# First loads issued behind two waits, the value columns rounded one step later, and two GpSimd steps exchanged

## The chip, the cores and the metric

The kernel runs on the 8 cores of one Trainium2 chip. All cores run the same program, each on a quarter of the rows of one of two sequences. The metric is the device time of the slowest core in microseconds (us). The median before is 401.81 us (three runs, 401.77 to 402.06).

## The reference, cut to what matters

The network adds four blocks to a stream x of shape (2, 2048, 256), each fed by a layer norm: causal attention with 16 heads of 16, a mixture of experts, a gated block, and the mixture again. The change touches only what stands ahead of the attention:

```python
qkv = sn_dense(batch, W_qkv, u_qkv, sigma_qkv)      # batch = layernorm(x)
# sn_dense: v = W @ u / |W @ u| ; u2 = W.T @ v / |W.T @ v|
#           sigma = v . W . u2  ; x @ (sigma_param / sigma * W)
att = softmax(mask(q @ k.T * hd**-0.5))
x = x + sn_dense(att @ v, W_proj, u_proj, sigma_proj)
```

Products of float32 are made as three products of a rounded high part and a remainder (the low part). So every operand of TensorE is rounded once by ScalarE or another engine, and the remainder is formed by VectorE or GpSimd.

## The kernel before, in words

A core owns 512 query rows and needs all 2048 key rows. The opening goes over a list of five inputs, `SEQ = ("q", 0, 1, 2, 3)`: the core's own rows, then four chunks of 512 key rows. The text calls the loads of these five inputs x0 to x4, and the loads of the query, key and value columns of W_qkv (256 columns each) w0, w1 and w2.

Every engine runs its own list of instructions in the written order and waits on semaphores. For input n the steps are:

- SyncE (SP) issues the loads. `load_x(n)` fills one of three 512 KB buffers, `load_w(n)` 256 KB of columns. After x3 come the two vectors u, spread over 128 partitions (`ub`), and four pieces of W_proj (`wp_raw`). x4 uses the buffer of x1 again and waits until input 1 has been transposed.
- VectorE makes the row statistics (`statistics(n)`, L1316 to L1325). It waits for the load in its own order: `statistics(0)`, `statistics(1)`, `split_low(0)`, `statistics(2)`, then in the loop over n: `keys_low(n, 0)`, `split_low(n+1)`, `keys_low(n, 1)`, `statistics(n+3)`.
- GpSimd (POOL) raises the variance to the power -1/2 (`inverse_std(n)`, L628 and L632), and forms the remainders of the weight columns (`projection_low(n)`, L651). It also makes the products of W_qkv and W_proj with u (`prod`, L673 and L676), which ScalarE sums in `sig_sums` (L779, L782) after the loop's fourth input.
- ScalarE (ACT) normalises the rows (`normalise(n)`, L771), rounds the transposed rows (`split_high(n)`, L750), the weight columns (`projection_high(n)`, L788) and the projected keys (`kst`, L812).
- TensorE (PE) transposes the normalised rows (L977), projects them in two halves of 128 columns (`project(n, m)`, L957 to L959), and makes the values and the first score blocks (L1076) between them.

VectorE then forms the rest of the transposed rows (`split_low(n)`, L1339) and of the keys (`keys_low(n, m)`, L1344); SP stores the split keys and reads them back in another layout. Two more transfers matter. ScalarE's queue issues `kp<-key_rows` (L795): one row of 8 KB copied eight times into each of two partitions, 128 KB in all. After the opening, groups of scores are made (L1099 is the first line of the main loop), then values, projection, experts. From there on TensorE is busy nearly without a pause.

Of the kernel before, what the change touches and what calls it, by code (L numbers as in the profile page):

```python
# [225 lines left out]
def build(nc, xk_in, xq_in, krow_in, live_in, wqkv_in, uqkv_in, sqkv_in, wproj_in, uproj_in, sproj_in,  # L226
# [11 lines left out]
    with ctx:  # L238
# [3 lines left out]
        def sem(name):  # L242
            return ctx.enter_context(nc.semaphore(name))
# [167 lines left out]
        s_x = [sem(f"s_x{n}") for n in range(NSEQ)]  # L411
# [52 lines left out]
        def src_tiles(n):  # L464
            if n < NSEQ:
                t = x if SEQ[n] == "q" else xs[xs_of[n]]
                return [t[:, i, :] for i in range(TPC)]
            return [x[:, HT * half_of[n] + i, :] for i in range(HT)]

        @block.sync  # L470
        def _(sp):
            xk_v = xk_in.rearrange("(c t p) d -> c p t d", t=TPC, p=P)

            def load_x(n):
                if SEQ[n] == "q":
                    sp.dma_start(x[:, :, :], xq_in.rearrange("(t p) d -> p t d", p=P)).then_inc(s_x[n], 16)
                else:
                    sp.dma_start(xs[xs_of[n]][:, :, :], xk_v[SEQ[n]]).then_inc(s_x[n], 16)
# [3 lines left out]
            def load_w(n):  # L482
                cols = slice(n * D, (n + 1) * D)
                sp.dma_start(wq[:, :, cols], wq_v[:, :, cols]).then_inc(s_w[n], 16)
# [2 lines left out]
            load_w(0)  # L487
            load_x(1)
            load_w(1)
            load_w(2)  # L490
            load_x(2)
            load_x(3)
            sp.dma_start(ub[:, 0:3 * D], uqkv_in[None, :].to_broadcast([P, 3 * D])).then_inc(s_u, 16)
            sp.dma_start(ub[:, 3 * D:4 * D], uproj_in[None, :].to_broadcast([P, D])).then_inc(s_u, 16)
            wp_v = wproj_in.rearrange("(g h d) n -> h d g n", h=HPG, d=HD)
# [116 lines left out]
        def _(pool):  # L612
# [12 lines left out]
            def inverse_std(n):  # L625
                pool.wait_ge(s_var, n + 1)
                tiles = len(src_tiles(n))
                pool.tensor_tensor(rstd[:, n, 0:tiles], vare[:, n, 0:tiles], mhalf[:, 0:tiles], ALU.pow).then_inc(s_rstd, 1)  # L628
                if n < NSEQ:

                    pool.wait_ge(s_rstd, n + 1)
                    pool.tensor_tensor(nshift[:, n, :], nmean[:, n, :], rstd[:, n, :], ALU.mult).then_inc(s_shift, 1)  # L632
# [15 lines left out]
            def projection_low(n, done):  # L648
# [20 lines left out]
            pool.tensor_tensor(counts, counts, live[:, 0:1].to_broadcast([P, H]), ALU.mult).then_inc(s_vones, 1)  # L669
            inverse_std(3)  # L670

            pool.wait_ge(s_u, 6 * 16)
            pool.tensor_tensor(prod[:, 0:KC * 3 * D].rearrange("p (k n) -> p k n", k=KC), wq[:, :, :],  # L673
                               ub[:, None, 0:3 * D].to_broadcast([P, KC, 3 * D]), ALU.mult).then_inc(s_prod, 1)
            inverse_std(4)
            pool.tensor_tensor(prod[:, KC * 3 * D:].rearrange("p (k n) -> p k n", k=NG), wp_raw[:, :, :],  # L676
                               ub[:, None, 3 * D:4 * D].to_broadcast([P, NG, D]), ALU.mult).then_inc(s_prod, 1)

# [61 lines left out]
        def _(act):  # L740
            def split_high(n):
                act.wait_ge(s_tr, n + 1)
                if n >= XTR and n < NSEQ:

                    act.wait_ge(s_k, (n - XTR + 1) * KC)
                    if SEQ[n - XTR] != "q":
                        act.wait_ge(s_vp, 2 * SEQ[n - XTR] + 2)
                to, frm = (xt[n % XTR][0], tr[:, :, :]) if n < NSEQ else (
                    xtf[half_of[n]][0], trf[:, :].rearrange("p (k t) -> p k t", k=KC))
                act.activation(to[:, :, :], frm, ACT.Copy).then_inc(s_xhi, 1)  # L750
# [9 lines left out]
            def values_out(i, half):  # L760
                if i + half == 0:
                    act.wait_ge(s_vones, 3)
                act.wait_ge(s_vp, 2 * i + half + 1)
                j = TPC * i + 2 * half
                act.activation(vt[:, j:j + 2, 0:H * VW].rearrange("p j (h w) -> p j h w", w=VW)[:, :, :, 0:HD],
                               pv.rearrange("p (j h w) -> p j h w", j=2, w=HD), ACT.Copy).then_inc(s_ve, 1)

            def normalise(n):
                act.wait_ge(s_shift, n + 1)
                for t, s in enumerate(src_tiles(n)):  # L770
                    act.activation(norm_of[n][:, t, :], s, ACT.Identity, scale=rstd[:, n, t:t + 1],  # L771
                                   bias=nshift[:, n, t:t + 1]).then_inc(s_xna, 1)

            def sig_sums():

                act.wait_ge(s_prod, 2)
                for k in range(KC):
                    cols = prod[:, k * 3 * D:(k + 1) * 3 * D]
                    act.activation(cols, cols, ACT.Copy, accum_out=vr[:, k:k + 1])  # L779
                for k in range(NG):  # L780
                    cols = prod[:, KC * 3 * D + k * D:KC * 3 * D + (k + 1) * D]
                    i = act.activation(cols, cols, ACT.Copy, accum_out=vr[:, KC + k:KC + k + 1])  # L782
                i.then_inc(s_sig, 1)

            def projection_high(n):
                act.wait_ge(s_w[n], 16)
                cols = slice(n * D, (n + 1) * D)
                act.activation(wq_hi[:, :, cols], wq[:, :, cols], ACT.Copy).then_inc(s_whi, 1)  # L788
# [9 lines left out]
            split_high(0)  # L798
            projection_high(1)
            normalise(1)  # L800
            projection_high(2)
            for n in range(NSEQ):
                for m in range(KC):
                    act.wait_ge(s_k, n * KC + m + 1)
                    i = n * KC + m
                    if i >= KST:

                        act.wait_ge(s_kst[i % KST], i // KST * 16)
                        last_n, last_m = divmod(i - KST, KC)
                        if last_m == 0 and SEQ[last_n] != "q":  # L810
                            act.wait_ge(s_kl[SEQ[last_n]], 2 * len(K_PARTS) * 16)
                    act.activation(kst[i % KST][:, 0, :], pk[m], ACT.Copy).then_inc(s_khi, 1)  # L812
                    if m == 0 and n + 1 < NSEQ:
                        split_high(n + 1)
                    if m == 1 and n + 2 < NSEQ:
                        normalise(n + 2)
                    if n >= 1 and SEQ[n - 1] != "q":
                        values_out(SEQ[n - 1], m)
                if n == NSEQ - 2:
                    sig_sums()  # L820
# [33 lines left out]
            act.wait_ge(s_sig, 16)  # L854
            for k in range(NSTEP):
                g, j, _, end = STEPS[k]
                w0, _ = step_cols(k)
                if k >= PRING:
# [907 lines left out]
```

## Time and profile before

| | |
|---|---|
| median of three runs | 401.81 us |
| the profiled execution's own time | 400.7 us |
| span from first to last instruction, slowest core (7) | 399.0 us |
| spans of the eight cores | 397.1 to 399.0 us |
| busy share TensorE, VectorE, ScalarE, GpSimd | 93%, 67%, 56%, 38% |

The page is read from the slices first: one row per engine, 40 slices of 10 us each, a digit being the busy tenths.

```profile
PE   0569899999999999999999999999999999999996
DVE  2366756798988989927336787586956769475443
PEclk9989999779999999999999999999999999999999
DMA  7856648369812002012036000000000000000000
```

TensorE is not full in the first ten slices only. A time in this document is counted from the span's start. The last row but one is the clock granted to TensorE, in tenths of full speed.

### The profile page before, as it was taken

The numbers are of one execution on the slowest core, as the hardware profiler recorded it, in microseconds if no ns is written. First come the engines' busy times: TensorE is split into PE (matmuls) and PEld (weight loads), VectorE is DVE, ScalarE is ACT, GpSimd is POOL, SyncE is SP. The second block draws the span as 40 slices with busy tenths as digits, with TensorE's granted clock in tenths as the row PEclk, the third lists the DMA queues.
The fourth block names the chain that finished last, engine by engine and source line by source line (L and its number), as shares of the span: only waits on it lengthen the run. The fifth ranks groups of instructions, "written<-read, shape, count | busy, mean of one in ns | idle before, by whom it ended". The sixth has DMA issues, their size and how long they took to land.

```text
span 399.0 us, 7494 instructions; the slowest of 8 cores (397.1 to 399.0 us)
## 1 busy us (share of the span) xinstructions
PE 369.4 (93%) x2778; PEld 300.1 (75%) x2778; DVE 269.2 (67%) x659; ACT 223.3 (56%) x391; POOL 152.0 (38%) x219
## 2 busy tenths in 40 slices
PE   0569899999999999999999999999999999999996
PEld 0357777765464555554479999999999999999996
DVE  2366756798988989927336787586956769475443
ACT  1747545257767777768866763635345463553331
POOL 6547034054523553462157492031332314323231
PEclk9989999779999999999999999999999999999999
DMA  7856648369812002012036000000000000000000
GB/s 164 200 183 197 226 139 180 71 161 230 164 40 81 1 3 81 2 51 110 0 95 240 0 2 2 0 2 2 1 2 2 0 2 1 2 2 26 2 2 26
DMA packets 14203, 26.89 MB, mean 67 GB/s; under 512 B 3293, under 2 KB 7752, under 8 KB 13768
## 3 DMA queue, kind: packets, MB, share of 16 engines
q1 hardware_dynamic: 13558, 26.24, 23.9%
q8 instruction: 22, 0.36, 0.4%
q10 hardware_dynamic: 610, 0.18, 0.3%
q14 instruction: 13, 0.11, 0.1%
HBM read 19.01 MB, written 5.78 MB: 62 GB/s over the span
## 4 chain that ended last, share of the span: by engine, by line
PE 71%; DVE 13%; ACT 6%; DMA 4%; issue 3%; SPq 1%; POOL 0%; ACTq 0%; DVEq 0%
PE ps L957 8%; PE ps L958 8%; PE ps L959 8%; PE bank L1076 8%; PE bank L1119 6%; PE bank L957 5%; PE ps L1096 5%; PE bank L959 5%; PE bank L958 5%; DMA xs<-xk_in 4%; PE ps L1099 4%; DVE part L1417 3%; PE bank L1122 2%; DVE hf L1663 1%; ACT pr L863 1%
## 5 line engine op out<-in xcount | busy, mean ns | idle before, releaser
L957 PE MATMUL ps<-xtf,whi 128*128 128x256 f32 x320 | 91.2, 285 | 1.4 <-DVE hf L1663 1.4
L958 PE MATMUL ps<-xtf,whi 128*128 128x256 f32 x320 | 90.5, 283 | 0.0
L959 PE MATMUL ps<-xtf,w_lo 128*128 128x256 f32 x320 | 90.5, 283 | 0.0
L737 POOL TENSOR_TENSOR hh<-hf,hh 128x512 fp32r<-128x512 f32 x30 | 39.4, 1313 | 105.7 <-ACT hh L933 105.7
L1076 PE MATMUL bank<-kp,qp 97*128 97x512 f32 x144 | 59.9, 450 | 3.2 <-DVE part L1417 1.8
L957 PEld LDWEIGHTS ps<-xtf,whi 128*128 128x128 f32 x320 | 61.2, 191 | 2.1 <-POOL w_lo L637 1.0
L933 ACT ACTIVATE hh<-hf 128x512 fp32r<-128x512 f32 x40 | 25.3, 632 | 66.7 <-DVE hf L1663 66.6
L958 PEld LDWEIGHTS ps<-xtf,whi 128*128 128x128 f32 x320 | 61.2, 191 | 0.0
L959 PEld LDWEIGHTS ps<-xtf,w_lo 128*128 128x128 f32 x320 | 61.2, 191 | 0.0
L1417 DVE TENSOR_REDUCE part<-bank 128x1 f32<-128x512 f32 x84 | 53.4, 684 | 6.7 <-PE bank L1076 6.5
L1663 DVE SCALAR_TENSOR_TENSOR hf<-ps,b,sil 128x256 f32<-128x256 f32 x80 | 34.9, 478 | 33.7 <-PE ps L959 20.6
L868 ACT ACTIVATE pr<-ps,exp_scale 128x1024 f32<-128x1024 f32 (+7 forms) x48 | 42.0, 925 | 16.5 <-PE ps L1099 16.4
L637 POOL TENSOR_TENSOR w_lo<-w_raw,whi 128x256 fp32r<-128x256 f32 x60 | 45.0, 772 | 5.4 <-ACT whi L758 5.2
L863 ACT ACTIVATE pr<-ps,exp_scale 128x1024 f32<-128x1024 f32 (+7 forms) x48 | 38.0, 802 | 14.9 <-PE ps L1096 14.1
L957 PE MATMUL bank<-whi,hh 128*128 128x256 f32 x160 | 45.9, 287 | 0.0
L1076 PEld LDWEIGHTS bank<-kp,qp 97*128 97x128 f32 x144 | 27.6, 200 | 23.7 <-DVE part L1417 13.8
L958 PE MATMUL bank<-w_lo,hh 128*128 128x256 f32 x160 | 45.3, 283 | 0.0
L959 PE MATMUL bank<-whi,hh 128*128 128x256 f32 x160 | 45.2, 283 | 0.0
L1583 DVE SCALAR_TENSOR_TENSOR x<-bank,gate,x 128x256 f32<-128x256 f32 x80 | 34.8, 476 | 14.8 <-PE bank L959 14.8
L704 POOL TENSOR_SCALAR_AFFINE_SELECT pr<-pr 128x128 f32<-128x128 f32 x64 | 20.9, 330 | 62.3 <-ACT pr L868 38.3
L1414 DVE CUSTOM_DVE_ANT_0 bank<-bank,mask_max 128x512 f32<-128x512 f32 x60 | 40.4, 712 | 4.4 <-PE bank L1076 4.2
L923 ACT ACTIVATE sil<-ps,b 128x256 f32<-128x256 f32 x80 | 33.3, 468 | 17.0 <-PE ps L959 16.9
(222 smaller groups left out, 696.8 us busy)
## 6 DMA issues: line engine op xcount, KB each, us to landing
w_raw<-wffn_in SPq DMA_DIRECT2D x10, 768.0 KB, 8.4
k_split<-kst SPq DMA_DIRECT2D x8, 512.0 KB, 3.6
kp<-k_split SPq DMA_DIRECT2D x6, 512.0 KB, 15.1
xs<-xk_in SPq DMA_DIRECT2D x4, 512.0 KB, 13.9
qp<-q_split SPq DMA_DIRECT2D x24, 64.0 KB, 3.9
kp<-kst SPq DMA_DIRECT2D x24, 64.0 KB, 2.1
kp<-k_split SPq DMA_DIRECT2D x3, 384.0 KB, 7.3
q_split<-kst SPq DMA_DIRECT2D x2, 512.0 KB, 3.2
```

The costliest lines, as they stand in the source:

```text
L637: pool.tensor_tensor(piece_of(wlo, wd_lo, piece), piece_of(wraw, wd_raw, piece), piece_of(whi, wd_hi, piece).bitcast(f32), ALU.subtract).t ...
L737: pool.tensor_tensor(hh[u % HRING][1][:, :, :], hf[u % 2][:, :, :], hh[u % HRING][0][:, :, :].bitcast(f32), ALU.subtract).then_inc(s_hlo, 1)
L863: act.activation(pr[k % PRING][:, :, w0:end], both[:, :, w0 - end + MINW:MINW], ACT.Exp, scale=exp_scale[:, 0:1]).then_inc(s_ex2, 2)
L868: act.activation(pr[k % PRING][:, 2 * r:2 * r + 2, w0:CH], ps2[r][:, :, w0:CH], ACT.Exp, scale=exp_scale[:, 0:1]).then_inc(s_ex2, 1)
L957: pe.matmul(out_ap, lh, rh, start=start, stop=False)
L958: pe.matmul(out_ap, lh, rl, start=False, stop=False)
L959: return pe.matmul(out_ap, ll, rh, start=False, stop=stop)
L1076: pe.matmul(psum[:, :], qp[g % RING][0:MROW, query_place(h), s * P:(s + 1) * P], kp[0:MROW, (HPG * g + h) // 2, c * CH:(c + 1) * CH], star ...
L1414: dve.tensor_tensor_reduce(out=ring[i % RING][:, :], in0=ring[i % RING][:, :], in1=mask_max[:, :], scale=1.0, scalar=-3e38, op0=ALU.add, o ...
L1417: dve.tensor_reduce(part[g % 2][:, h, s, c:c + 1], ring[i % RING][:, :], AX.X, ALU.max).then_inc(s_mx, 1)
L1583: i = dve.scalar_tensor_tensor(xs_, py[u % 2][:, t * D:(t + 1) * D], gate[ph % 2][:, t, e:e + 1], xs_, ALU.mult, ALU.add)
L1663: i = dve.scalar_tensor_tensor(hf[u % 2][:, k, :], ps2[u % 2][:, 1, k * HALF:(k + 1) * HALF], b13[:, 1, KC * e + k:KC * e + k + 1], sil[u ...
```

## The change

The order of the first loads changes: x2 is issued ahead of w2. SP then waits until x1 has landed before it issues x3 and w2, and until x2 has landed before it issues the two u and W_proj. ScalarE rounds the value columns (w2) inside the loop, after the rounding of input 1's transposed rows, rather than ahead of the loop. GpSimd makes the last input's power before the long product with u, rather than after it.

```diff
--- before.py
+++ after.py
@@ -487,9 +487,12 @@
             load_w(0)
             load_x(1)
             load_w(1)
+            load_x(2)
+
+            sp.wait_ge(s_x[1], 16)
+            load_x(3)
             load_w(2)
-            load_x(2)
-            load_x(3)
+            sp.wait_ge(s_x[2], 16)
             sp.dma_start(ub[:, 0:3 * D], uqkv_in[None, :].to_broadcast([P, 3 * D])).then_inc(s_u, 16)
             sp.dma_start(ub[:, 3 * D:4 * D], uproj_in[None, :].to_broadcast([P, D])).then_inc(s_u, 16)
             wp_v = wproj_in.rearrange("(g h d) n -> h d g n", h=HPG, d=HD)
@@ -669,10 +672,10 @@
             pool.tensor_tensor(counts, counts, live[:, 0:1].to_broadcast([P, H]), ALU.mult).then_inc(s_vones, 1)
             inverse_std(3)
 
+            inverse_std(4)
             pool.wait_ge(s_u, 6 * 16)
             pool.tensor_tensor(prod[:, 0:KC * 3 * D].rearrange("p (k n) -> p k n", k=KC), wq[:, :, :],
                                ub[:, None, 0:3 * D].to_broadcast([P, KC, 3 * D]), ALU.mult).then_inc(s_prod, 1)
-            inverse_std(4)
             pool.tensor_tensor(prod[:, KC * 3 * D:].rearrange("p (k n) -> p k n", k=NG), wp_raw[:, :, :],
                                ub[:, None, 3 * D:4 * D].to_broadcast([P, NG, D]), ALU.mult).then_inc(s_prod, 1)
 
@@ -798,7 +801,6 @@
             split_high(0)
             projection_high(1)
             normalise(1)
-            projection_high(2)
             for n in range(NSEQ):
                 for m in range(KC):
                     act.wait_ge(s_k, n * KC + m + 1)
@@ -812,6 +814,8 @@
                     act.activation(kst[i % KST][:, 0, :], pk[m], ACT.Copy).then_inc(s_khi, 1)
                     if m == 0 and n + 1 < NSEQ:
                         split_high(n + 1)
+                        if n == 0:
+                            projection_high(2)
                     if m == 1 and n + 2 < NSEQ:
                         normalise(n + 2)
                     if n >= 1 and SEQ[n - 1] != "q":
```

## Rows read from the trace of the kernel before

**Rows 1.** The page's first line: span, instructions, and the spans of all cores.

```profile
span 399.0 us, 7494 instructions; the slowest of 8 cores (397.1 to 399.0 us)
```

**Rows 2.** Chain of waits of core 7, 0 to 30 us: start, length, what held it.

```profile
2.87 1.93 SPq L484
4.85 17.51 DMA xs<-xk_in
22.38 1.42 DVE stats L1316 x4
25.07 1.14 DVE xt L1339
```

**Rows 3.** Issues of x2 and x3 (ns, starts), landings (us); w2; x4.

```profile
L478 SPq DMA_DIRECT2D xs<-xk_in x2: 1957/2237/2517, 4.8 to 6.8; - x2
DMA to landing us min/median/max: 16.8/17.2/17.5
...
wq<-wqkv_in SPq DMA_DIRECT2D x1, 256.0 KB, 11.6
...
xs<-xk_in SPq DMA_DIRECT2D x1, 512.0 KB, 6.1
```

**Rows 4.** Issue of the key-row copy; ScalarE's queue from 12 to 20 us: packets, MB, share.

```profile
7.94 0.47 ACTq L795 DMA_DIRECT2D kp<-key_rows  x1
...
q10 hardware_dynamic: 42, 0.12, 8.0%
```

**Rows 5.** Timeline of core 7, ScalarE: start, length, line, work, and idle before it.

```profile
18.21 0.61 ACT L788 ACTIVATE wq_hi<-wq 128x512 fp32r<-128x512 f32 x1
21.10 1.03 ACT L750 ACTIVATE xt<-ps 128x1024 fp32r<-128x1024 f32 x1 [0.97 <-PE ps L977]
22.49 0.60 ACT L812 ACTIVATE kst<-ps 128x512 fp32r<-128x512 f32 x1 [0.36 <-PE ps L959]
25.87 2.08 ACT L771 ACTIVATE xs<-xs,nshift,rstd 128x256 f32<-128x256 f32 x4 [2.78 <-POOL nshift L632]
29.82 1.02 ACT L750 ACTIVATE xt<-ps 128x1024 fp32r<-128x1024 f32 x1 [1.11 <-PE ps L977]
48.77 0.84 ACT L779 ACTIVATE prod<-prod 128x768 f32<-128x768 f32 x1
```

**Rows 6.** Timeline of core 7, VectorE, rounding remainders of inputs 2 and 3.

```profile
30.88 1.22 DVE L1339 TENSOR_TENSOR xt<-ps,xt 128x1024 fp32r<-128x1024 f32 x1 [1.44 <-ACT xt L750]
36.00 1.22 DVE L1339 TENSOR_TENSOR xt<-ps,xt 128x1024 fp32r<-128x1024 f32 x1 [0.23 <-ACT xt L750]
```

**Rows 7.** Timeline of core 7, GpSimd, 29 to 40 us.

```profile
30.11 3.49 POOL L673 TENSOR_TENSOR prod<-wq,ub 128x1536 f32<-128x1536 f32 x1
35.25 1.01 POOL L628 TENSOR_TENSOR rstd<-vare,mhalf 128x4 f32<-128x4 f32 x1 [1.65 <-DVE vare L1325]
36.48 2.41 POOL L676 TENSOR_TENSOR prod<-wp_raw,ub 128x1024 f32<-128x1024 f32 x1
```

**Rows 8.** Stretches: five engines' busy time, granted clock, DMA; core 7 twice, then core 0.

```profile
28.00:31.00 3.00, 3.00 (x13) 2.71 (x12) 1.49 (x9) 1.62 (x2) 2.15 (x4) 0.50 0.62 212
54.00:57.00 3.00, 2.90 (x18) 2.39 (x19) 2.39 (x5) 0.00 (x0) 1.80 (x1) 1.00 0.35 89
...
54.00:57.00 3.00, 3.00 (x12) 2.48 (x11) 0.27 (x1) 0.41 (x1) 0.00 (x0) 0.59 0.58 184
```

**Rows 9.** The main loop's first score (L1099): core 7; cores 0 and 5, after L1339.

```profile
82.58 1.05 PE L1099 MATMUL ps<-qp,kp 98*128 98x512 f32 x2
...
33.87 1.23 DVE L1339 TENSOR_TENSOR xt<-ps,xt 128x1024 fp32r<-128x1024 f32 x1 [0.49 <-ACT xt L750]
...
81.81 1.06 PE L1099 MATMUL ps<-qp,kp 98*128 98x512 f32 x2
...
32.76 1.23 DVE L1339 TENSOR_TENSOR xt<-ps,xt 128x1024 fp32r<-128x1024 f32 x1 [0.49 <-ACT xt L750]
...
81.27 1.06 PE L1099 MATMUL ps<-qp,kp 98*128 98x512 f32 x2
```

## The prediction

> **What bounds the kernel now.** I read the slices of the page first: TensorE is full from about 90 us on and not before, so a change in the opening is worth what it moves the start of the full part. That start is the first L1099 of the main loop, 82.58 us on core 7 [rows 9]; the span is 399.0 [rows 1], so 316.4 us follow it, and on cores 0 and 5 the rest is of the same length within some tenths. Whatever the opening gains up to L1099, the end gains.
>
> The chain of waits then says what the opening hangs on: one transfer, x2, issued at 4.85 and landing at 22.36 [rows 2]. VectorE sits in front of it, because `statistics(2)` stands in its list ahead of `keys_low(0, 0)` and `split_low(1)`. From 22.38 it makes the statistics and one key remainder, and only at 25.07 the remainder L1339 that TensorE needs for input 1. ScalarE had the high part ready at 22.13 [rows 5]. So 2.9 us of this wait are VectorE's place in line.
>
> Why does a load of 512 KB take 17.5 us? x2 is issued at 4.85 and x3 at about 6.8; they land 17.5 and 16.8 us later, at 22.4 and 23.6 [rows 2, 3]. Both are late together and 1.3 us apart. w2, issued just ahead at 2.87, lands after 11.6 us, at 14.5 [rows 2, 3]. Between 14.5 and 22.4 something slows x2. ScalarE's queue shows it: the copy of the key rows, issued at 7.94, puts eight 8 KB pieces into each of two partitions. In the stretch 12 to 20 us that queue moves 0.12 MB in 42 packets and takes 8.0% of sixteen engines' time, 10 engine-microseconds [rows 4]. I read this as two DMA engines being shared with the key rows while the other fourteen run ahead; a load is complete when its slowest part is.
>
> **The change, part by part.** *x2 ahead of w2.* On the slow engines x2 takes the place of w2 (256 KB) and needs as much again. The first half lands where w2 does now, 14.5; the second at the pace that x2 has now, half of 7.9 us: 18.4. Bounds: 14.5 (no slower than w2) and 21.6 (only the half of 1.3 us less that 256 KB cost between x2 and x3). The middle one is nearest to both rows. `statistics(2)` then runs from 18.4 to about 20.5, hidden in VectorE's idle time before 22.1. L1339 for input 1 runs at 22.2 instead of 25.07: -2.9 us there.
>
> *x3 and w2 held until x1 has landed.* x1 is in at 12.7. The two then stand behind x2 on the slow engines, which still work on x2, so holding leaves no gap there. The bytes up to and including w2 are now x0, w0, x1, w1, x2, x3, w2: the same sum as up to x3 before. So w2 lands where x3 does now, 23.6, and x3 half of 1.3 us earlier, 23.0. Bounds for w2: 19 (if the loads in flight share the engines and the key rows delay only what is big) and 24.8 (issued at 13.2, 11.6 us as now). I take 23.6, as x3's landing row holds the same work.
>
> By the rule of the Trainium skill in "DMA: Bandwidth & Descriptors", section "Queues, rings and completion order", each DMA engine takes the descriptors of a queue in ring order and goes round between queues packet by packet. The 1.3 us between x2 and x3 agree with ring order. By it what is issued behind x2 never delayed x2, and w2 comes at 23.6 and the time at 400.3 as below; by a free sharing among all loads in flight it would come at 19 and the time be 398.8.
>
> *ScalarE rounds w2 in the loop.* One instruction of 0.61 us moves from 18.21, where ScalarE had time, to behind `split_high(1)`, which ends at 22.13 [rows 5]. If w2 were in, it would end at 22.75 and hold the next `kst` back by 0.3 us (22.49 now). With w2 at 23.6 ScalarE stands 1.5 us. Behind it wait, in order, `kst` of (0, 1) (for VectorE's `keys_low` and SP's store of the queries) and `normalise(2)`, for which TensorE waits. Working: 23.6 + 0.61 = 24.3; `kst` 0.60, 24.9; `normalise(2)` 2.08, 27.0, against 25.87 + 2.08 = 27.95 now [rows 5]: only 1.0 us gained. Then `kst` (1, 0) 0.60, 27.6, and `split_high(2)` 1.03, 28.6, against 29.82 + 1.02 = 30.84 now. The extra 1.3 us come from TensorE: now its eight transposes run on half the clock, which the trace shows at 0.50 from 28 to 31 us [rows 8] after the engine had stood from 22.5 to 26.3, and ScalarE waits 1.11 us for them. In the new order the pieces of standing are 1 and 2.5 us long, and the last transposes follow `normalise(2)` directly. L1339 for input 2 goes from 30.88 to 28.6 [rows 6], -2.3.
>
> *u and W_proj held until x2 has landed; x4.* SP reaches them at 18.4 instead of 9.4. Few descriptors are ahead by then, so I take two issues of about 0.5 and four of 0.4 us: SP is free again at about 21, where x4's wait ends now too. x4 takes 6.1 us from issue to landing [rows 3], 27.2, and its statistics are wanted at 30.4 in the new order. Free, with 3 us of cover; past that each us costs one. Bounds 0 and 1.5.
>
> *GpSimd's two steps.* Now the power at 35.25 starts right as its input comes (GpSimd had waited 1.65 us), so the long product (3.49, at 30.11) does not delay it [rows 7]. Exchanging gains nothing on this core; it moves the two products behind the power, to an end at 35.25 + 1.2 + 3.49 + 2.41 = 42.4 less the gain. ScalarE wants them at 48.77 [rows 5, 7]: 6 us of cover. `projection_low(2)` waits for the later rounding until 24.3, but the values need it only after 31. Sum: 0.
>
> *From there to L1099.* L1339 of input 3 comes 5.1 us after that of input 2 now (36.00 less 30.88 [rows 6]), so 33.7. From there to L1099 the cores differ: 46.6 us on core 7, 47.9 on core 0 (81.81 less 33.87) and 48.5 on core 5 [rows 6, 9]. Core 0 has a second stretch of half clock at 54 to 57 us (0.59), core 7 has none (1.00) [rows 8]. Core 7 would get to L1099 at 80.3 to 81.6. Core 0, whose x3 landed at 22.8, by the same steps: L1339 of input 3 at 32.7 and L1099 at 80.6. The slowest core should come at 81.1: 1.5 us before 82.58.
>
> The profiled execution took 400.7, 1.7 more than its span and 1.1 less than the median; 399.2 for it, and for the median 401.8 - 1.5 = 400.3.
>
> **The rivals.**
>
> 1. *w2 in time.* If w2 lands before 22.1, `normalise(2)` starts at 23.4, L1339 of input 2 at 27.1 and of input 3 at 32.2; the slowest L1099 at 79.6, 3.0 earlier: 398.8. For it: fewer loads in flight, and every engine but two has room. Against: the 1.3 us between x2 and x3, which speak for a backlog.
>
> 2. *The opening moves, the end does not.* The half clock comes elsewhere: a new stretch before 35 us, or the one at 54 to 57 on the core that is last, or a later end of the low stretch near 85. One of these costs 1 to 1.3 us (core 7 against core 0 above): 401.6. Or x2 is held by the key rows to 21.6 all the same, with the same result. For it: cores 0 and 5 were 2 to 3 us ahead of core 7 at L1339 and only 0.8 and 1.3 at L1099 [rows 6, 9].
>
> 3. *Slower: the held loads are late.* Place: ScalarE in front of `projection_high(2)`. It decides from a landing of w2 at 24.7 (25.87 less 0.61 and 0.60), past which `normalise(2)` starts later than now; the price is one for one. If the 16.8 us from issue to landing that x3 has now counted from the issue at 13, w2 would come near 30 and cost 5; at 27 it costs 2.3, less some tenths of clock: 403.5. Against: most of the 16.8 is older work in the ring, which is done by 13. The Trainium skill's "DMA: Bandwidth & Descriptors", section "Rules for kernel authors", says to issue a transfer early and wait for it late, which speaks against these holds; by that alone the kernel gets slower, to that 403.5.
>
> **How the numbers follow.** The forecast 400.3 has 0.50, with its own range of 399.4 to 401.1; w2 in time 0.20; nothing left at the end 0.21; late loads 0.09. About 0.2%, 0.8 us, is what a measurement can tell from no change, so faster means below 401.0. Faster: 0.9 of the first, all of the second, a tenth of the third, 0.67. Slower, above 402.6: the last, and a tenth of the third, 0.11. Same: 0.22. The range of 398.5 to 402.4 leaves out the late loads, the lower part of the first rival and the edge of the second, 0.18.
>
> **What would show it.** x2 landing between 16 and 19 us, and no wait of VectorE for it after 19. ScalarE's L788 for w2 at 23 to 24 with a DMA as its releaser (right), or at 22.2 behind L750 (rival 1). L1339 of input 1 at 22 to 23 on core 7. L1099 of the slowest core near 81. The forecast is wrong if x2 still lands after 21, if VectorE now waits for x3 or x4, or if L1099 moves and the last instruction does not.

## The result, and the profile after

The changed kernel took 405.69 us (median of five executions, 402.96 to 406.44), the kernel before in the same session 402.06. The ratio is 1.0075, with a 95% interval of 1.0052 to 1.0098: slower by 3.0 us (3.6 by the two medians). The forecast was 400.3 us and faster. Executions in a slower state of the chip (four of the kernel before, two of e9's ten, one each of e14's and e16's) are left out of all ratios and mean spans. The profiled execution took 406.11 us, 1.7 more than its span, as before.

The page of the changed kernel, its first line and the slices that answer to those of before:

```profile
span 404.4 us, 7494 instructions; the slowest of 8 cores (398.4 to 404.4 us)
...
PE   0674989999999999999999899999999999999996
...
PEclk9998799959999999999999999999999999999999
DMA  7595647729923001104018000000000000000000
```

The slowest core is core 5. In the kernel before the slowest was at 399.0 [rows 1]. TensorE is again full from the tenth slice on, and its clock now falls in the fourth and fifth slices too, between 30 and 50 us. So the opening has to be read.

Line numbers shift by up to four: L1339 is now L1343, L1076 (the first score blocks) L1080, L1099 (the main loop's first score) L1103, L788 L791.

**What came as forecast.** Core 5, VectorE, statistics (L1320) and rounding remainders (L1343) of inputs 1 to 3:

```profile
17.98 1.41 DVE L1320 BATCH_NORM_STATS2 stats<-xs 128x6 f32<-128x256 f32 x4 [4.26 <-DMA xs<-xk_in]
20.58 1.22 DVE L1343 TENSOR_TENSOR xt<-ps,xt 128x1024 fp32r<-128x1024 f32 x1
...
25.50 1.22 DVE L1343 TENSOR_TENSOR xt<-ps,xt 128x1024 fp32r<-128x1024 f32 x1 [0.51 <-ACT xt L753]
28.60 1.41 DVE L1320 BATCH_NORM_STATS2 stats<-xs 128x6 f32<-128x256 f32 x4 [1.28 <-DMA xs<-xk_in]
31.69 1.23 DVE L1343 TENSOR_TENSOR xt<-ps,xt 128x1024 fp32r<-128x1024 f32 x1 [0.22 <-ACT xt L753]
```

x2 is in at 17.98 (forecast 18.4), and its statistics start at 15.2 to 18.5 us on the eight cores, on average 3.3 us sooner than before. The remainder of input 3 is at 31.69; over the cores it comes 2.4 us sooner on average, as forecast (-2.3). The wait in the fourth row, 1.28 us for `xs`, is x4 coming late: the first sign of what follows.

**What did not.** The queue of SP on core 5, first after the change, then before:

```profile
17.97 0.34 SPq L496 DMA_DIRECT2D ub<-uqkv_in  x1
18.36 0.43 SPq L497 DMA_DIRECT2D ub<-uproj_in  x1
18.83 1.82 SPq L501 DMA_DIRECT2D wp_raw<-wproj_in  x4
20.70 0.42 SPq L478 DMA_DIRECT2D xs<-xk_in  x1
21.17 2.39 SPq L524 DMA_DIRECT2D q_split<-kst  x2
30.07 2.64 SPq L512 DMA_DIRECT2D qp<-q_split  x6
32.76 4.74 SPq L530 DMA_DIRECT2D kp<-kst  x6
```

```profile
23.06 2.09 SPq L521 DMA_DIRECT2D q_split<-kst  x2
27.09 2.64 SPq L509 DMA_DIRECT2D qp<-q_split  x6
29.77 3.71 SPq L527 DMA_DIRECT2D kp<-kst  x6
```

The rounded queries are stored to DRAM (`q_split<-kst`), SP waits for the first of the two stores, loads them back as `qp`, and only then issues the six copies of chunk 0's keys to `kp`. After the change the store is issued 1.9 us earlier, at 21.17, and the next instruction comes 3.0 us later, at 30.07. The transfers of the stretch 15 to 40 us on core 5 (KB each, median us from issue to landing), after and before:

```profile
q_split<-kst SPq DMA_DIRECT2D x2, 512.0 KB, 8.9
...
xs<-xk_in SPq DMA_DIRECT2D x1, 512.0 KB, 7.9
```

```profile
q_split<-kst SPq DMA_DIRECT2D x2, 512.0 KB, 3.7
...
xs<-xk_in SPq DMA_DIRECT2D x1, 512.0 KB, 4.8
```

The store takes 8.9 us where it took 3.7 (4.9 to 9.6 over the cores, before 3.2 to 3.7). u and W_proj now stand right in front of x4 and of it. TensorE is the one that pays; its only wait for a transfer from 18 to 90 us, and its first score block on the same core, after the change and before:

```profile
PE bank L1080 <- DMA kp<-kst: 5.2, 1, 5.2
...
39.13 1.19 PE L1080 MATMUL bank<-kp,qp 97*128 97x512 f32 x2 [5.17 <-DMA kp<-kst]
```

```profile
35.75 0.63 PE L1076 MATMUL bank<-kp,qp 97*128 97x512 f32 x2
```

After the change all eight cores wait there, 1.8 to 5.2 us; before, none did. The wait goes with the lateness of u: on cores 0, 3 and 6 x2 is in early and u is issued at 13.2 to 13.7 us, TensorE waits 1.8 to 1.9 us, and the spans are 398.4 to 399.1; on the other five u is issued at 17.1 to 18.5, TensorE waits 3.5 to 5.2 us, and the spans are 400.8 to 404.4. Then the clock, in stretches of core 5 (after the busy times of five engines: granted clock, DMA share, GB/s):

```profile
15.00:19.00 4.00, 4.00 (x18) 3.34 (x17) 1.02 (x4) 1.84 (x3) 0.00 (x0) 1.00 0.20 35
...
35.00:38.00 3.00, 0.00 (x0) 0.00 (x0) 0.00 (x0) 0.21 (x1) 2.77 (x2) 1.00 0.35 89
38.00:42.00 4.00, 2.87 (x7) 2.32 (x8) 1.41 (x4) 0.00 (x0) 0.00 (x0) 0.53 0.91 308
42.00:45.00 3.00, 3.00 (x14) 2.70 (x13) 0.69 (x1) 0.97 (x2) 0.00 (x0) 0.50 0.53 154
...
58.00:62.00 4.00, 4.00 (x18) 3.42 (x18) 1.10 (x2) 0.02 (x1) 0.55 (x1) 0.59 0.60 178
```

From 15 to 19 us the hold leaves the DMA engines at a share of 0.20; the same engines are then wanted all at once. From 35 to 38 TensorE does nothing, and right after it the clock is at the lower of its two levels, 1.2 GHz, for 7 us. A second such stretch comes at 58. The main loop's first score:

```profile
87.25 1.05 PE L1103 MATMUL ps<-qp,kp 98*128 98x512 f32 x2
```

So all that x2 gained is given back at this one wait, and more: on core 5 the block starts 3.4 us later than before, over the eight cores 0.9 later on average (37.9 against 37.0). Set beside the slowest core of before, core 7, the sum closes. Its first score block started at 38.98, that of core 5 here at 39.13. From there to the main loop core 5 needs 48.1 us against 43.6 (82.58 [rows 9] less 38.98), 4.5 more, with the two stretches of half clock in it; on core 3, which has none between the first score block and the long stretch that every core has from some 70 us on, it is 43.7. From the main loop to the end it is 317.2 against 316.4. 0.1 + 4.5 + 0.8 = 5.4, the difference of the spans.

### The profile page after: what moved, and what is told of

The parts are those of the page before. It is cut to its first block, busy times and chain, and to the rows that moved or that the text cites. A ratio compares the mean times of both kernels' runs of the same rounds, so it can differ in the third digit from the quotient of the medians.

```text
span 404.4 us, 7494 instructions; the slowest of 8 cores (398.4 to 404.4 us)
## 1 busy us (share of the span) xinstructions
PE 373.5 (92%) x2778; PEld 303.6 (75%) x2778; DVE 269.9 (67%) x659; ACT 223.1 (55%) x391; POOL 151.9 (38%) x219
## 4 chain that ended last, share of the span: by engine, by line
PE 69%; DVE 12%; DMA 6%; ACT 6%; issue 3%; SPq 3%; POOL 0%; ACTq 0%; DVEq 0%
PE bank L1080 9%; PE ps L961 8%; PE ps L962 8%; PE ps L963 8%; PE bank L1123 6%; PE ps L1100 5%; PE bank L961 5%; PE bank L962 5%; PE bank L963 5%; PE ps L1103 4%; DMA xs<-xk_in 4%; DVE part L1421 3%; PE bank L1126 2%; DMA q_split<-kst 2%; DVE hf L1667 1%
## 5 line engine op out<-in xcount | busy, mean ns | idle before, releaser
L1080 PE MATMUL bank<-kp,qp 97*128 97x512 f32 x144 | 60.7, 458 | 8.1 <-DMA kp<-kst 5.2
L1080 PEld LDWEIGHTS bank<-kp,qp 97*128 97x128 f32 x144 | 28.2, 205 | 28.5 <-DVE part L1421 13.3
```

Source lines behind the costliest of these rows:

```text
L1080: pe.matmul(psum[:, :], qp[g % RING][0:MROW, query_place(h), s * P:(s + 1) * P], kp[0:MROW, (HPG * g + h) // 2, c * CH:(c + 1) * CH], star ...
```

## The experiments

Each kernel ran beside the kernel before on the same chip. Two numbers stand beside each median: the mean span over all cores and executions, and the mean of the slowest core's span, which with 1.7 us added (2.0 in e14 to e17) is the time. For the kernel before, pooled over 114 executions, they are 398.9 and 400.5; for the changed kernel 400.2 and 403.5.

### Which part loses: e1, e2, e7, e12

e1 takes the second wait out of the changed kernel. e2 puts that wait alone into the kernel before. e7 puts only the two moves on ScalarE and GpSimd into the kernel before. e12 moves the second wait behind u, so that W_proj alone is held.

```diff
# e1, from the changed kernel
-            sp.wait_ge(s_x[2], 16)
# e2, from the kernel before
+            sp.wait_ge(s_x[2], 16)
             sp.dma_start(ub[:, 0:3 * D], ...
# e12, from the changed kernel
-            sp.wait_ge(s_x[2], 16)
             sp.dma_start(ub[:, 0:3 * D], ...
             sp.dma_start(ub[:, 3 * D:4 * D], ...
+            sp.wait_ge(s_x[2], 16)
             wp_v = ...
```

> The changed kernel without its second wait: u and W_proj are issued right behind w2, from about 11 us. Theory (holding u and W_proj until x2 has landed leaves most DMA engines standing from 15 to 19 us and puts 0.79 MB ahead of x4 and of the store of the queries): the DMA share from 15 to 19 us is above 0.5, the store of the queries lands within 5 us of its issue at 21, TensorE's wait for the first keys (5.2 us on the slowest core of the changed kernel) is under 2 us, and the time is 399.5 (398 to 401). Rival (the hold of x3 and w2 and ScalarE's later rounding cost the time): the time stays at 404 or above with the wait for w2 ahead of L791. Rival (the clock alone): TensorE has the same waits, and the time differs only by half clock.

Measured: 401.88 us, ratio 0.9997 (0.9978 to 1.0016); mean core 398.1, slowest 400.3. The loss is gone, the forecast gain is not there. The queue of SP and TensorE's wait on core 5:

```profile
20.32 2.96 SPq L523 DMA_DIRECT2D q_split<-kst  x2
26.36 2.64 SPq L511 DMA_DIRECT2D qp<-q_split  x6
29.04 3.70 SPq L529 DMA_DIRECT2D kp<-kst  x6
```

```profile
PE bank L1079 <- DMA kp<-kst: 1.6, 1, 1.6
```

The store is issued 2.7 us sooner than before and the loads behind it 0.7 us sooner. Seven of eight cores still wait 1.4 to 2.6 us for `kp`, and of the 3.3 us that x2 comes sooner on average, 0.8 are left at the first score block.

> The kernel before with the second wait alone: u and W_proj are issued once x2 has landed, all else as before. Theory: x2 lands at 20 to 22 us as before, x4's issue comes after 22.5 instead of 21, the store of the queries lands about 31 instead of 27 to 28.6, the first score of a key chunk (38.98 on core 7) comes 1 to 3 us later, and the time is 404 (403 to 405.5). Rival (the second wait is harmless, since everything it holds is wanted late): the time is 402, or below because x2 lands earlier without u and W_proj beside it.

Measured: 408.45 us, ratio 1.0153 (1.0136 to 1.0170); mean core 403.4. More than expected: here x2's statistics start at 17.4 to 19.9 us, on average 1.8 us later than in the changed kernel, the held loads go out at 17.1 to 19.9, and they stand in front of the store as well. The first score block comes at 39.7 on average, 2.6 us later than before. On core 4 the store takes 9.6 us and TensorE waits 3.6 us for `kp`:

```profile
q_split<-kst SPq DMA_DIRECT2D x2, 512.0 KB, 9.6
```

> The kernel before with only the two moves: ScalarE rounds w2 behind chunk 0's rows, and GpSimd takes the last inverse deviation ahead of the long product; the loads as before. Theory: both lie in time that the engines have to spare while x2 is late, 401.8 to 402.3 us (no change). Rival (the moves cost, and hide a gain of the loads): 402.8 us or more.

Measured: 402.71 us, ratio 0.9997 (0.9973 to 1.0020); mean core 398.9. The two moves on ScalarE and GpSimd are worth nothing by themselves.

> The changed kernel with the second wait moved behind the two transfers of u, so that W_proj alone (0.25 MB in four transfers) is held until x2 has landed. Theory (what the second hold cost is u's slow broadcast late in the loads, ahead of x4 and the queries' store): the store lands in 6 us or less, TensorE waits 1.5 to 2.6 us for kp, 401.8 to 402.8 us. Rival (what costs is that SyncE stands and 14 engines idle, whatever is held): 404 to 406 us.

Measured: 402.16 us, ratio 1.0006 (0.9983 to 1.0028); mean core 398.2. Holding W_proj alone costs nothing, though SP stands until x2 is in, 13.8 to 18.7 us over the cores and 18.3 on core 2, as in the changed kernel. The store and TensorE's wait on that core:

```profile
q_split<-kst SPq DMA_DIRECT2D x2, 512.0 KB, 5.0
```

```profile
PE bank L1080 <- DMA kp<-kst: 1.7, 1, 1.7
```

So it is not the wait on SP: it is u, the 0.5 MB that are one row of 4 KB written into each of 128 partitions, when it comes late.

### Where u could go: e3, e10, e11

e3 issues u and W_proj behind chunk 0's first keys, without the second wait; e10 issues them behind the two query stores (with x2 ahead of w2 and the GpSimd exchange, and no holds); e11 is e10 with ScalarE's move.

```diff
# e10, in the loop over the inputs on SP
                 if c == "q":
+                    sp.dma_start(ub[:, 0:3 * D], ...
+                    ...
                     stored(n * KC)
                     load_queries(0)
```

> The changed kernel with u and W_proj issued only behind the first keys of chunk 0, so that x4 and the store of the queries find the queue empty. Theory: x4 lands 5 us after its issue and the store 3.5 us after its own, the first score of a key chunk comes at 33 to 35 us, the slowest L1103 (first score of the main loop) at 79 to 80 instead of 87, and the time is 398.5 (397.5 to 400). What could spoil it: the products with u end after 46 us and ScalarE waits for them; then 400 to 401. Rival (the rest of the change costs the time): 403 or above.

Measured: 408.11 us, ratio 1.0151 (1.0128 to 1.0174). The half of the expectation on the store came true: on core 3 the first score block starts at 35.5 with no wait for `kp`, and seven of the eight cores have none. The other half did not. GpSimd and ScalarE on core 3:

```profile
45.84 3.49 POOL L676 TENSOR_TENSOR prod<-wq,ub 128x1536 f32<-128x1536 f32 x1 [13.08 <-DMA wp_raw<-wproj_in]
```

```profile
51.72 0.84 ACT L781 ACTIVATE prod<-prod 128x768 f32<-128x768 f32 x1 [3.49 <-POOL prod L678]
```

The product with u starts at 45.84 only, so ScalarE stands 3.5 us in front of its sums, and the next rounded keys (`kst`) follow behind them at 55.08. TensorE then waits up to 4.3 us, its clock is at the lower level from 56 to 67 us, and the main loop starts at 89.22. How the loss divides between the wait and the clock, no run here shows.

> The kernel before with x2 ahead of w2, GpSimd's last inverse deviation ahead of its long product (both from the change), and u and W_proj issued behind the queries' two stores, where SyncE otherwise stands 4 to 6 us for the first store. Theory (the loads' bytes ahead of the store, u's slow broadcast above all, set when chunk 0's keys are in place): the store lands in 3.5 to 4.5 us, the kp transfers are issued at 28 to 29.5 us, the first score block comes at 34 to 36 us with less than 1 us of wait for kp, and the product with u ends by 39 us, ahead of ScalarE's sums at 45: 399.5 to 400.8 us. Rival (u's transfer then stands ahead of the qp and kp loads, and costs there what it cost ahead of the store): 402 to 405 us, with a wait of 2 us or more for kp.

Measured: 406.72 us, ratio 1.0116 (1.0076 to 1.0156). The rival held, and the price is above its range: TensorE waits 3.7 to 5.9 us for `kp` on all cores. Two stretches of core 7, the first while the stores and x4 are under way, the second when u and W_proj are left in front of the `qp` loads:

```profile
24.00:27.00 3.00, 2.74 (x16) 2.43 (x17) 2.93 (x13) 2.44 (x6) 0.17 (x1) 1.00 0.97 365
...
28.00:31.00 3.00, 1.95 (x11) 1.55 (x11) 2.98 (x6) 2.72 (x6) 0.11 (x1) 1.00 0.98 92
```

At the same DMA share, 0.97 and 0.98, 365 GB/s are moved in the one and 92 in the other. That it is u and not W_proj shows in the packets of the second stretch, as W_proj's rows are of 1 KB and u's longer one of 3 KB:

```profile
DMA packets 102, 0.28 MB, mean 92 GB/s; under 512 B 4, under 2 KB 4, under 8 KB 102
```

u's bytes are few, and dear.

> The same with ScalarE's rounding of w2 moved too (the changed kernel without both waits, and u and W_proj behind the queries' stores). Theory (ScalarE's move is worth nothing by itself): within 0.5 us of the run with w2 rounded at the old place. Rival (rounding behind chunk 0's transposed rows holds up ScalarE there, as it stood 0.3 to 2.9 us for w2 in the run without waits): slower than that run by 1 us or more.

Measured: 407.09 us, ratio 1.0116 (1.0090 to 1.0141), 0.4 us from e10: ScalarE's move is worth nothing here either.

### What the load order is worth: e4, e6, e8, e9, e13, e19

e6 is the changed kernel without either wait. e8 and e19 are the kernel before with x2 ahead of w2 and nothing else. e4 and e13 split the key-row copy into two transfers of one row, from the kernel before and from e8. e9 is e1 with chunk 0's `kp` copies issued ahead of the wait for the store.

```diff
# e8 and e19, from the kernel before
-            load_w(2)
             load_x(2)
+            load_w(2)
             load_x(3)
# e4 and e13
-            act.dma_start(kp[PROW:ROWS, ...], row_s[:, None, :].to_broadcast([2, NPAIR, N]))
+            for r in range(2):
+                act.dma_start(kp[PROW + r:PROW + r + 1, ...], row_s[r:r + 1, None, :].to_broadcast([1, NPAIR, N]))
...
# e9, SP's loop: for chunk 0, ahead of its stores
                 if c != "q":
                     first_group(n * KC, c)
+                if n == 1:
+                    stored(0)
+                    load_queries(0)
...
-                if c == "q":
-                    stored(n * KC)
-                    load_queries(0)
```

> The kernel before, with the copy of the key rows issued as one transfer for each of its two partitions instead of one for both, which should put it on more DMA engines. Theory (two engines that carry the key rows are what makes x2 late): x2 lands by 17 us instead of 20 to 22, VectorE's wait for it is under 3 us, and the time is 399.5 (398.5 to 401). Rival (x2 is late because all loads in flight share the engines): x2 lands at 20 to 22 as before, and the time stays at 402.

Measured: 401.68 us, ratio 0.9995 (0.9971 to 1.0019). x2's statistics start 1.4 us sooner on average, at 16.7 to 20.4, where the theory had x2 in by 17; the time does not move (mean core 398.1). My reading of [rows 4], that the key rows hold x2 back, is borne out for that part of the delay, and it is worth nothing in the time.

> The changed kernel without either wait on SyncE: x2 stays ahead of w2, and the two moves on ScalarE and GpSimd stay. Theory (the loss is the hold of u and W_proj alone; what x2 gains is taken back because TensorE's first score block waits for chunk 0's keys, which come behind the queries' store and loads on SyncE): x2 lands at 17 to 19 us, the first score block still waits 1 to 2.5 us for a kp transfer, 401.5 to 402.1 us, the same as with the first hold alone (401.9). Rival (the first hold costs too: with it ScalarE waited 2.3 us for w2 at 21.05 us on core 5 and SyncE stood until 10.4 us): without it 400.3 us or less.

Measured: 402.40 us, ratio 0.9993 (0.9969 to 1.0016); mean core 398.4. With the first wait or without it, the time is the same. Four of the eight cores wait 1.3 to 1.9 us for `kp`; on the other four x2's statistics start at 19.4 to 19.9 us only.

> The kernel before with x2 issued ahead of w2 and nothing else. Theory: x2 2 us earlier, w2 as much later and now in ScalarE's way ahead of the first rows, so little is left: 401.5 to 402.3 us, with a wait for a kp transfer at the first score block where x2 came early. Rival (the order of the loads is the whole gain, the other parts only cost): 400.5 us or less.

> x2 ahead of w2 alone, once more, in more rounds. Theory (the gain of 0.28% there was a true one): ratio 0.996 to 0.999. Rival (it was one of many near-equal measurements): 0.999 to 1.001.

Measured: 401.32 us, ratio 0.9972 (0.9954 to 0.9990) the first time, and 401.91 us, 1.0002 (0.9984 to 1.0020), the second. The mean core is 398.2 in both. The first gain did not repeat: it is not to be counted. Here only one core waits for `kp` in either profile (1.7 and 1.1 us). What stands in the way is w2, which then comes behind x2: in e8 ScalarE waits 1.6 to 5.3 us for it, up to 20.1 to 20.8, ahead of the first rows.

> The changed kernel without the second wait, and on SyncE the six kp transfers of chunk 0 are issued ahead of the wait for the queries' store and of the six qp loads. In the run without the second wait, chunk 0's rows were ready at 25.5 us on core 5 and their kp transfers were issued at 29.0, behind that wait. Theory (SyncE's order behind the query store is what took back the gain): the kp transfers are issued 3 us earlier, the qp loads 2 to 3 us later, so the first score block waits 0.5 to 1.5 us less than the 1.4 to 2.6 us there: 400.4 to 401.2 us. Rival (what is gained in front is given back by TensorE's clock whatever the wait): 401.9 us.

Measured: 403.41 us, ratio 1.0013 (0.9988 to 1.0039). The wait for `kp` is gone on all cores, but TensorE stands 0.5 to 2.3 us at the same score block on seven of the eight, with no releaser named; the `qp` loads, issued 3 us later there, are the likely cause. Exchanging the two groups on one queue moves the wait.

> The kernel before with x2 issued ahead of w2, and the copy of the two key rows issued as two transfers of one row each. Theory (once x2 comes at 16 to 19.5 us, the queries' store bounds the first score block, so an earlier x2 is worth little more): 400.9 to 401.6 us, as with x2 first alone (401.3), and a wait of 1 to 2 us for kp. Rival (the two engines that carry the key rows still set x2's landing, and it counts): 400.3 us or less.

Measured: 402.41 us, ratio 1.0002 (0.9985 to 1.0020). That is above the expected range. There are waits of 1.5 to 3.7 us for `kp` on six cores. As expected, an x2 that is a little earlier still (its statistics start at 17.3 on average, 17.7 in e8) is worth nothing while the store is late.

### u without its transfer: e14 to e18

If u's broadcast is what takes x2's gain back, its removal must give it. In e14 u's row goes into one partition, TensorE multiplies it by a row of ones into two PSUM banks that are empty until the scores, and VectorE copies these to `ub`. e15 is that with x2 ahead of w2, e16 with the key rows split too, e17 with the GpSimd exchange.

```diff
# e14, from the kernel before; SP's two transfers of u go
+            act.dma_start(ub[0:1, 0:3 * D], uqkv_in[None, :])
+            act.dma_start(ub[0:1, 3 * D:4 * D], uproj_in[None, :])
...
             transposes(0)
+            for i in range(2):
+                pe.matmul(bank[6 + i][:, :], ones[0:1, :], ub[0:1, i * CH:(i + 1) * CH], start=True, stop=True)
...
             split_low(0)
+            for i in range(2):
+                dve.tensor_copy(ub[:, i * CH:(i + 1) * CH], bank[6 + i][:, :])
             statistics(2)
```

> The kernel before with u brought to the partitions in another way: its two rows are loaded once, into one partition, TensorE multiplies them by a row of ones into the two PSUM banks that are still empty, and VectorE copies them to ub; the 0.5 MB of u's broadcast goes from the DMA engines. The loads are in their old order. Theory (here x2 is late and TensorE comes to the first score block with no wait for kp, so u's transfer takes little): 401.3 to 402.3 us. Rival (u's broadcast slows the loads ahead of it too): x2 lands more than 1 us earlier on most cores, 400.5 us or less.

> The same with x2 ahead of w2. Theory (what x2 gains was taken back by the queries' store, which u's broadcast holds up): the store lands in 3 to 4 us, the kp transfers of chunk 0 are issued by 28 us, the first score block comes at 33.5 to 35 us with no wait for kp or less than 1 us, and the time is 399.3 to 400.6 us, against 401.3 with x2 first alone. Rival (the bytes of the other loads, or the clock, take it back whatever u does): 401.3 us or more.

Measured: e14 402.03 us, ratio 0.9997 (0.9982 to 1.0012); e15 402.18 us, ratio 1.0000 (0.9984 to 1.0015). The mean core of e14 is at 397.9, so u's removal alone is worth 1.0 us there, and x2 first alone 0.7. The steps of the theory came on half of the cores: in e15 the stores land after 3.1 to 4.7 us, no core waits for `kp`, the first score block starts at 34.2 to 34.5 on four cores, and the mean core is at 397.6, 1.3 us under the kernel before. The time did not: the slowest core is at 400.3 on average, as ever. Core 3 of e15, the slowest, shows why, on VectorE and in TensorE's waits:

```profile
19.92 1.29 DVE L1470 COPY ub<-bank 128x512 f32<-128x512 f32 x2 [2.78 <-PE bank L1153]
21.12 1.39 DVE L1321 BATCH_NORM_STATS2 stats<-xs 128x6 f32<-128x256 f32 x4
```

```profile
PE bank L1153 <- DMA ub<-uproj_in: 1.3, 1, 1.3
```

u's rows, fifth in ScalarE's queue, came late; TensorE stood for them, VectorE stood for TensorE, and x2's statistics stood behind the copies. On four cores these statistics start with no wait for x2: it had been there (the expectation below says five; it is these four).

> The same, and the copy of the two key rows issued as two transfers of one row each. Theory (with the store no longer late, an earlier x2 counts): 0.3 to 1 us under the run without it. Rival (x2 is no longer the bound): the same within 0.3 us.

> u by TensorE and x2 first, with the change's exchange on GpSimd (the last inverse deviation ahead of the long product). Theory (the product starts at about 26 us where u and W_proj are there early, so it ends before the last deviation is wanted at 30 to 32 us and the exchange only puts it later, where ScalarE's sums at 45 us still leave room): the same as without it within 0.4 us. Rival (the product stands in x4's way): faster by 0.5 us or more.

Measured: e16 402.70 us, ratio 1.0010 (0.9990 to 1.0031); e17 402.04 us, ratio 0.9990 (0.9971 to 1.0009). The mean cores are at 397.3 and 397.5: the same picture, with the same copies in the way.

e18 mends this: u's rows are loaded first on ScalarE's queue, TensorE's product stands ahead of the first transposes, and ScalarE copies to `ub` while it waits for w2.

```diff
# e18, from e17; VectorE's two copies go
+            act.dma_start(ub[0:1, ...)              # now ahead of the key rows
...
+            for i in range(2): pe.matmul(bank[6 + i] ...)
             transposes(0)
...
             normalise(1)
+            for i in range(2):
+                act.activation(ub[:, i * CH:(i + 1) * CH], bank[6 + i][:, :], ACT.Copy)
             projection_high(2)
```

> x2 ahead of w2 and the exchange on GpSimd, with u brought to the partitions by TensorE as in the run before, but mended where that one stood in its own way: u's rows are the first loads on ScalarE's queue, TensorE's four passes (3.8 us there) stand ahead of the first transposes, where it is idle until 9.3 us, and ScalarE takes the two copies to ub while it waits for w2 (3.6 us there), in place of VectorE, whose copies stood ahead of x2's statistics on five cores and made them 1 to 2 us later. Theory (the wide spread over the cores there, 395.7 to 400.1 us between the tenth and the ninetieth of a hundred core spans, came from those copies): x2's statistics at 16 to 19 us on all cores, no wait for kp, the slowest core 398.3 us or less, 399.0 to 400.4 us in all. Rival (the spread is TensorE's clock, whose half-speed stretches come by chance of each core's gaps): the mean core gains again, the slowest of eight does not, 401.3 to 402.3 us.

Measured: 400.25 us (399.09 to 401.09), ratio 0.9948 (0.9927 to 0.9968); mean core 396.5, slowest 398.4. It beats the kernel before clear of noise, and so the changed one. Core 5, the slowest, on TensorE, ScalarE and SP:

```profile
4.78 3.75 PE L1155 MATMUL bank<-ub,ones 1*128 1x512 f32 x4 [4.78 <-DMA ub<-uproj_in]
```

```profile
17.81 1.05 ACT L805 ACTIVATE ub<-bank 128x512 f32<-128x512 f32 x2
20.38 0.63 ACT L788 ACTIVATE wq_hi<-wq 128x512 fp32r<-128x512 f32 x1 [1.52 <-DMA wq<-wqkv_in]
```

```profile
22.43 2.23 SPq L520 DMA_DIRECT2D q_split<-kst  x2
25.54 2.65 SPq L508 DMA_DIRECT2D qp<-q_split  x6
28.24 3.71 SPq L526 DMA_DIRECT2D kp<-kst  x6
```

The product lies where TensorE has nothing to do, the copies where ScalarE waits for w2. SP goes on 3.1 us after the store's issue (2.9 to 6.0 on the cores), where it took 5.8 to 10.1 in the changed kernel. The first score block starts at 33.2 to 36.6 on the cores, 2.1 us sooner on average than before. On core 5 ScalarE waits for w2 until 20.38; the change's move on ScalarE would be the next thing to try with it, and was not run.

The store is not what sets e18 apart from x2 first alone. In e19's profile it lands after 4.1 us on average, here after 3.9. What comes sooner are the loads ahead of it: x2's statistics at 16.1 against 18.2, w2's rounding at 19.4 against 20.8, and with them the store's issue at 21.6 against 22.8 and the first score block at 34.9 against 36.8. e8's profile lies between the two in all four. So u's broadcast also costs the loads beside it, the rival of e14. No run has e18's u with the loads in their old order, so how much of the 0.5% is x2's and how much u's stays open.

## Why the prediction was wrong

*x2 ahead of w2.* Right: 18.4 forecast, 18.46 on core 7, for which it was worked out, and 17.98 on core 5; on cores 0, 3 and 6 it is in by 13.7, below the lower bound of 14.5. The remainder of input 1 comes at 21.07 and 20.58 there, before the 22.2 forecast.

*x3 and w2 held until x1 has landed.* The direction was safe and the size wrong. w2 was forecast for 23.6; ScalarE rounds it at 19.7 to 21.1 on six cores and at 22.5 and 22.9 on two, with at most 1.3 us of waiting. My sum in ring order, taken with the Trainium skill's "DMA: Bandwidth & Descriptors", section "Queues, rings and completion order", gave 23.6; the free sharing that I set against it gave 19, and most cores lie nearer to that. e6 shows that the first wait is worth nothing either way.

*ScalarE's and GpSimd's moves.* Priced at little and at 0; e7 has 0.9997.

*u and W_proj held until x2 has landed.* This is the step that failed. I priced it at 0 with bounds of 0 and 1.5 us and took x4 for all that stands behind it, with 3 us of cover. On core 5 there was no cover left: x4 took 7.9 us, not 6.1, VectorE was ready for it at 27.3 and not at 30.4, and stood 1.28 us. And behind x4 in SP's list stand the queries' stores, their loads and chunk 0's key copies, none of which the step named. The store went from 3.7 us to 8.9, TensorE stood 5.2 us, and by e1 and e2 the hold costs 4 and 6 us in all. That the wait itself is harmless and u's late transfer is not is shown by e12.

*From input 3 to L1099.* I took this stretch, 46.6 to 48.5 us, as a length that moves with its start. On the cores of the changed kernel it is 48.7 to 55.6. It held a second chain, store, loads, key copies, first score block, which starts at the queries and not at x2. Before, that chain ended just in time and so did not show as a wait in any row: on core 5 the sixth key copy goes out at about 33 us and none landed in less than 2.0, so by this estimate it was in at 35 at the earliest, and TensorE came at 35.75. An x2 that is earlier uncovers it without the hold of u (1.4 to 2.6 us in e1) and on four cores with no hold at all (1.3 to 1.9 in e6).

*The rivals.* w2 came in time on most cores, as in the first, and 398.8 did not follow, since the gain stopped at the first score block. The second had the half clock right in kind: new stretches came, and the slowest core, which has two, is 4.5 us longer between the first score block and the main loop. The third had the side right and the place wrong: not ScalarE in front of w2, but TensorE in front of `kp`. The sentence of the Trainium skill that I set beside it, from "DMA: Bandwidth & Descriptors", section "Rules for kernel authors", to issue a transfer early and to wait for it late, is borne out for u: 1.0153 with the second hold alone. The holds of W_proj (e12) and of x3 and w2 (e1 beside e6) cost nothing.

*Why the gain of x2 never showed in the time.* The time is that of the slowest of eight cores. In e1, e6, e8 and e19 the mean core gains 0.5 to 0.8 us, and the slowest loses 0.2 to gains 0.9. In one profile of e12, the second and the fourth core shown:

```profile
core 2: 396.1 us, clock 0.987
core 3: 402.0 us, clock 0.975
```

The first score block comes at 36.2 and 37.2 on them, after waits of 1.7 and 1.8 us for `kp`. Core 3 then has two stretches of half clock, from 38 and from 55 us; core 2 has neither, and nearly the whole difference is there by the main loop's first score (85.3 and 79.6). Which core gets such stretches after its gaps changes from run to run. That the gaps cause them is argued from their order in time (core 5 of the changed kernel stands from 35 to 38 and is at 0.50 to 0.53 from 38 to 45), not shown by a run that removes one gap and nothing else. e18, which leaves 0.3 us of the wait for `kp` on one core and 0.2 on another, is, besides e8's first measurement, the one version whose slowest core gained as the mean did (2.1 and 2.3 us).

## What to carry to other kernels

Before holding a load back, list everything that stands behind it in its queue up to the next wait of a busy engine, stores included, and price each; a transfer that ends just in time shows no wait in the profile and has no cover. When several cores run the same program, a gain on the mean core counts only when the slowest has it: compare both. Where a small operand is spread over all partitions by DMA, look at the GB/s of that stretch, not at the bytes: one row through TensorE with a row of ones cost 3.75 us of an idle engine, and with that and x2 first the loads beside it and the first score block came sooner.

## What the hardware showed that I had not expected

- A broadcast is slow for its bytes. In e10, with u and W_proj left in front of the queries' loads, the DMA engines were busy to 0.98 and moved 92 GB/s; in the stretch from 24 to 27 us, at 0.97, 365. u's 384 KB took 7.5 us from issue to landing. The Trainium skill's "DMA: Bandwidth & Descriptors", section "Latency and other measured facts", tells of copies whose partitions' rows lie 4 or 8 MiB apart and run at 103 GB/s, and infers streams that meet in one channel of memory. u's 128 reads are all of one row; whether the cause is the same no run here shows.
- TensorE's clock falls to its lower level, 0.50, for stretches of 3 to 7 us in the opening of the kernel before and of the changed one, at places that differ among the cores of one execution: in the changed kernel from 35 us on core 2, from 38 on cores 5 and 7, from 52 on core 6, and on cores 0 and 3 not at all before 73.
